# A graph attention layer and a graph sum layer in one pass: the end handled stripe by stripe, and V built by other engines

## What was changed

32 units of sums, those whose ring slots no load needs (HELD = 208 onward to the last stripe), are taken out of the main loop and run after its last `attend`; they alternate between two pairs of PSUM banks. The last stripe's softmax and norm go by the same `post` as every other stripe's, with VectorE's steps set between those additions. A unit's two additions become one. The last step per output group is one VectorE pass from PSUM with the ReLU and the division, and an addition on GpSimd. For V, column 64 of Wh holds the inverse of the row factors, so that one product makes the denominators too; the low halves of the first table are subtracted on VectorE and scaled on ScalarE (even groups) or GpSimd (odd groups). VectorE makes the masks of a unit ahead of the work on V. The first stripe's row of s is broadcast by a stationary operand of stride zero, and the first two units' transposes come before it.

```diff
+HELD = (NS * NC - SLOTS) * UC
+LAST_POST = {7: 2, 13: 5, 16: 6, 18: 7}
...
+        def low1_done(eng, c):
+
+            eng.wait_ge(sem("v_lo1_act"), c // 2 + 1)
+            after(eng, sem("v_lo1_pool"), (c + 1) // 2)
...
+        def pair(v):
+
+            return psA[:, 2:4] if v >= HELD and v % 2 else psL
+
         def sum_bank(v, i):

-            return psA[:, 2 + i] if v >= NU - US and v % 2 == 0 else psL[:, i]
+            return pair(v)[:, i]
...
-            pool.wait_ge(sem("i_s"), 1)
-            for b in range(B):
-                pool.tensor_scalar(diag[:, b], identf[:], s0[:, b:b + 1], 1.0, ALU.mult,
-                                   ALU.mult).then_inc(sem("i_diag"), 1)
...
-                pool.tensor_tensor(vt[c % 2][:, 1, :, 0:D], Wh[:, tiles, 0:D],
-                                   columns(ev2, tiles.start, tiles.stop, D), ALU.mult).then_inc(sem("v_t2"), 1)
+                pool.tensor_tensor(vt[c % 2][:, 1], Wh[:, tiles, 0:DX],
+                                   columns(ev2, tiles.start, tiles.stop, DX), ALU.mult).then_inc(sem("v_t2"), 1)
...
+                if c % 2:
+                    pool.wait_ge(sem("v_rest1"), c + 1)
+                    pool.tensor_scalar(V[:, tiles, DX:VW], vt[c % 2][:, 0], LOW, 1.0, ALU.mult,
+                                       ALU.mult).then_inc(sem("v_lo1_pool"), 1)
...
-                if s < NS - 1:
+                if s < NS:
                     post(s, k)
...
-                pool.wait_ge(sem("f_rdeg"), f + 1)
-                pool.tensor_scalar(rzero[:, tiles], rdeg[:, tiles], 0.0, 1.0, ALU.mult,
-                                   ALU.mult).then_inc(sem("f_rzero"), 1)
-                pool.wait_ge(sem("f_rzero"), f + 1)
-                pool.tensor_tensor(x1s[:, tiles, :], x1s[:, tiles, :], columns(rzero, tiles.start, tiles.stop, D),
-                                   ALU.add).then_inc(sem("f_x1"), 1)
+                pool.wait_ge(sem("f_mean"), f + 1)
+                pool.tensor_tensor(outs[:, tiles, :], outs[:, tiles, :], x1s[:, tiles, :],
+                                   ALU.add).then_inc(sem("f_out"), 1)
...
-            dve.tensor_scalar(rs1, rstd0, VMAX * LOW, None, ALU.mult).then_inc(sem("i_rs"), 1)
+            need("i_g", 5)
+            dve.tensor_scalar(rs1, rstd0, g_inv, None, ALU.mult).then_inc(sem("i_rs"), 1)
             need("i_ps_tm")
             dve.tensor_reduce(stT, psL[0:1, 1, 0:P], AX.X, ALU.max).then_inc(sem("i_stT"), 1)
+            need("i_rs", 2)
+            dve.reciprocal(Wh[:, :, D], rs1).then_inc(sem("i_unit"), 1)
...
             def add(v):

-                for i in range(2):
-                    ct = 2 * GT * (v % US) + GT * i
-                    dve.wait_ge(l2_done, 2 * v + i + 1)
-                    after(dve, added, 2 * (v - US) + i + 1)
-                    dve.tensor_tensor(acc[:, ct:ct + GT, :], acc[:, ct:ct + GT, :],
-                                      psL[:, i, 0:GW].rearrange("p (t w) -> p t w", w=HW),
-                                      ALU.add).then_inc(added, 1)
+                ct = 2 * GT * (v % US)
+                dve.wait_ge(l2_done, 2 * v + 2)
+                after(dve, added, 2 * (v - US) + 2)
+                held = acc[:, ct:ct + 2 * GT, :].rearrange("p (i t) w -> p i (t w)", i=2)
+                dve.tensor_tensor(held, held, pair(v)[:, :, 0:GW], ALU.add).then_inc(added, 2)
...
-                dve.tensor_scalar(buf[:, 1, :, D], e2[:, tiles], VMAX, None, ALU.mult).then_inc(sem("v_te2"), 1)
-                dve.tensor_scalar(buf[:, 0, :, D], e1[:, tiles], VMAX * LOW, None, ALU.mult).then_inc(sem("v_t1"), 1)
-                dve.tensor_tensor(buf[:, 0, :, 0:D], Wh[:, tiles, 0:D], columns(ev1, tiles.start, tiles.stop, D),
-                                  ALU.mult).then_inc(sem("v_t1"), 1)
...
-            def v_low(c):
-
-                tiles = slice(UT * c, UT * c + UT)
+                    low1_done(dve, c - 2)
+                dve.tensor_tensor(buf[:, 0], Wh[:, tiles, 0:DX], columns(ev1, tiles.start, tiles.stop, DX),
+                                  ALU.mult).then_inc(sem("v_p1"), 1)
...
+            def v_rest(c):
...
                 need("v_hi1", c + 1)
-                need("v_t1", 2 * c + 2)
-                dve.scalar_tensor_tensor(out=V[:, tiles, DX:VW], in0=V[:, tiles, 0:DX], scalar=-LOW,
-                                         in1=vt[c % 2][:, 0], op0=ALU.mult, op1=ALU.add).then_inc(sem("v_lo1"), 1)
-
+                need("v_p1", c + 1)
+                dve.tensor_tensor(buf[:, 0], buf[:, 0], V[:, tiles, 0:DX], ALU.subtract).then_inc(sem("v_rest1"), 1)
+
+            need("i_unit")
             v_part(0)
             below(0)
             below(1)
+            masks(0)
+            v_rest(0)
             v_part(1)
-            v_low(0)
-            masks(0)
...
-                if u > LAG:
+                if LAG < u <= HELD + LAG:
                     add(u - LAG - 1)
                 if u + 2 < NU:
                     below(u + 2)
+                if u + 1 < NU:
+                    masks(u + 1)
+                if u + 1 < NV:
+                    v_rest(u + 1)
                 if u + 2 < NV:
                     v_part(u + 2)
-                if u + 1 < NV:
-                    v_low(u + 1)
                 if u == 1:
                     row_factors()
-                if u + 1 < NU:
-                    masks(u + 1)
...
-            settle(len(due))
-
-            def last_add(v):
-
-                for i in range(2):
-                    ct = 2 * GT * (v % US) + GT * i
-                    need("l2_done", 2 * v + i + 1)
-                    need("added", 2 * (v - US) + i + 1)
-                    bank = sum_bank(v, i)
-                    dve.tensor_tensor(acc[:, ct:ct + GT, :], acc[:, ct:ct + GT, :],
-                                      bank[:, 0:GW].rearrange("p (t w) -> p t w", w=HW),
-                                      ALU.add).then_inc(added, 1)
+            for w in range(NU - US - HELD):
+                add(HELD + w)
+                if w in LAST_POST:
+                    post(NS - 1, LAST_POST[w])

...
-                    for v in (NU - US + 2 * f, NU - US + 2 * f + 1):
-                        last_add(v)
+                    add(NU - US + 2 * f)
+                    add(NU - US + 2 * f + 1)
...
-                    dve.tensor_tensor(outs[:, tiles, :], psA[:, (f - 1) % 2, :].rearrange("p (t d) -> p t d", t=8),
-                                      columns(rdeg, tiles.start, tiles.stop, D), ALU.mult).then_inc(sem("f_mean"), 1)
-                    need("f_mean", f)
-                    need("f_x1", f)
-                    dve.scalar_tensor_tensor(out=outs[:, tiles, :], in0=outs[:, tiles, :], scalar=0.0,
-                                             in1=x1s[:, tiles, :], op0=ALU.max, op1=ALU.add).then_inc(sem("f_out"), 1)
+                    dve.scalar_tensor_tensor(out=outs[:, tiles, :], in0=psA[:, (f - 1) % 2, :].rearrange("p (t d) -> p t d", t=8),
+                                             scalar=0.0, in1=columns(rdeg, tiles.start, tiles.stop, D),
+                                             op0=ALU.max, op1=ALU.mult).then_inc(sem("f_mean"), 1)
...
+                need("v_p1", c + 1)
+                act.activation(V[:, tiles, 0:DX], buf[:, 0], ACT.Copy).then_inc(sem("v_hi1"), 1)
...
+            def v_low(c):
+
+                tiles = slice(UT * c, UT * c + UT)
+                need("v_rest1", c + 1)
+                act.activation(V[:, tiles, DX:VW], vt[c % 2][:, 0], ACT.Copy, scale=LOW).then_inc(sem("v_lo1_act"), 1)
...
+                if u == 0:
+                    v_high(0)
                 below(u)
-                if u < NV:
+                if u == 0:
+                    v_low(0)
+                if 2 < u <= NV and u % 2:
+                    v_low(u - 1)
+                if 0 < u < NV:
                     v_high(u)
...
-            need("h2_ready", NS - 1)
-            need("i_alpha")
-            need("i_beta")
             scaled(NS - 1)
-            need("l_mn")
-            act.activation(p3, p2[:], ACT.Exp).then_inc(sem("l_exp"), 1)
+            for k in range(US - 2, US):
+                post(NS - 2, k)
+            for k in range(8):
+                post(NS - 1, k)
...
-            need("i_s")
-            need("i_UT", 2)
-            pe.transpose(psL[0:D, 0, 0:P], s0, identf[:]).then_inc(sem("i_ps_sT"), 1)
-            need("i_tm")
-            need("i_g", 1)
-            pe.transpose(psL[0:1, 1, 0:P], tm, identf[:]).then_inc(sem("i_ps_tm"), 1)
-            need("i_stT")
-            pe.matmul(psL[:, 1, 0:1], ones[0:1, :], stT, start=True, stop=True).then_inc(sem("i_ps_T"), 1)
-            need("i_diag", B)
-            for b in range(B):
-                last = pe.matmul(psA[:, 2, P * b:P * b + P], ones, diag[:, b], start=True, stop=True,
-                                 skip_group_check=True)
-            last.then_inc(sem("i_ps_s"), 1)
+            def row_of_s():
+
+                need("i_tm")
```

(79 more changed lines are left out.)

## The program it belongs to

```
def attention(h, adj, W, a):           # adj: 8192 x 8192 int32, about 16 ones a row
    Wh = h @ W                          # 8192 x 64
    e = leaky_relu((Wh @ a1)[:, None] + (Wh @ a2)[None, :], 0.2)
    att = softmax(where(adj > 0, e, -9e15), axis=1)
    return elu(att @ Wh)

def graph_sum(x, adj, U):
    deg = adj.sum(axis=0)
    agg = einsum('ji,jd->id', adj, x)   # the transposed adjacency
    return relu(agg @ U.T / deg[:, None])

x = x + attention(relu(layernorm(x)), adj, W, a)
x = x + graph_sum(relu(layernorm(x)), adj, U)
```

## Baseline

| | |
|---|---|
| median of 3 runs | 914.61 us |
| profiled execution, its time | 912.28 us |
| its span | 910.2 us |
| PE busy | 865.6 us (95%) |
| DVE busy | 754.6 us (83%) |
| ACT busy | 560.7 us (62%) |
| POOL busy | 306.7 us (34%) |
| chain that ended last | PE 87%, DVE 6%, issue 3%, ACT 1% |
| mean granted TensorE clock | 0.982 |

### Its profile

One profiled execution on the slowest core, in us unless ns is written; L12 is line 12 of the kernel. 1 busy time (PEld: TensorE's weight loads), 2 busy tenths in 40 slices (PEclk: granted clock), 3 DMA queues, 4 the chain that ended last, 5 costly groups with the idle time before them and its releaser, 6 DMA issues.

```text
span 910.2 us, 33898 instructions
## 1 busy us (share of the span) xinstructions
PE 865.6 (95%) x14676; PEld 856.7 (94%) x14676; DVE 754.6 (83%) x1548; ACT 560.7 (62%) x992; POOL 306.7 (34%) x571
## 2 busy tenths in 40 slices
PE   5678999999999999999999999999999999999696
PEld 5578999999999999999999999999999999999685
DVE  6897878888788888888887888888888878888787
ACT  4575786766576656766576656767675766666111
POOL 3564334342241324243342314243332413232022
PEclk9689999999999999999999999999999999999998
DMA  7999999797979979797969889797969799720133
GB/s 137 146 201 108 113 112 104 79 100 76 105 79 100 100 80 98 79 98 79 104 73 104 93 89 98 79 98 79 103 74 104 83 96 104 75 30 7 43 82 70
DMA packets 52021, 83.80 MB, mean 92 GB/s; under 512 B 10464, under 2 KB 18720, under 8 KB 51616
## 3 DMA queue, kind: packets, MB, share of 16 engines
q0 software_dynamic: 33792, 67.11, 75.3%
q1 hardware_dynamic: 16880, 13.47, 5.2%
q10 hardware_dynamic: 1200, 1.05, 0.4%
HBM read 278.73 MB, written 4.23 MB: 311 GB/s over the span
## 4 chain that ended last, share of the span: by engine, by line
PE 87%; DVE 6%; issue 3%; ACT 1%; POOL 0%; DVEq 0%; ACTq 0%; POOLq 0%
PE psA L943 49%; PE psL L965 23%; PE psT L924 12%; DVE sums L711 1%; ACT below L790 1%; DVE masks L538 1%; PE psL L910 1%; DVE sums L551 0%; DVE adj_ring L730 0%; DVE V L601 0%; DVE masks L542 0%; ACT att L801 0%; POOL p L296 0%; PE psA L901 0%; DVE adj_ring L722 0%
## 5 line engine op out<-in xcount | busy, mean ns | idle before, releaser
L790 ACT ACTIVATE below<-s_rows,t_column 128x512 int8<-128x512 f32 x768 | 485.1, 721 | 81.6 <-DVE masks L538 81.6
L943 PE MATMUL psA<-V,masks 128*128 128x130 f16 x8192 | 511.6, 221 | 10.9 <-DVE masks L542 10.9
L943 PEld LDWEIGHTS psA<-V,masks 128*128 128x128 fp8e4 x8192 | 479.8, 99 | 11.9 <-issue 10.9
L551 DVE TENSOR_TENSOR sums<-sums,psL 128x258 f32<-128x258 f32 x480 | 202.4, 423 | 112.4 <-PE psL L965 104.0
L965 PE MATMUL psL<-h,adj_ring 128*128 128x129 f16 x3968 | 266.9, 221 | 7.9 <-DVE sums L551 7.6
L965 PEld LDWEIGHTS psL<-h,adj_ring 128*128 128x128 fp8e4 x3968 | 236.5, 98 | 9.8 <-DVE sums L551 9.8
L538 DVE TENSOR_TENSOR masks<-psT,below 128x1024 uint16<-128x1024 uint16 x256 | 174.8, 683 | 13.3 <-PE psT L924 10.7
L542 DVE TENSOR_TENSOR masks<-psT,masks 128x1024 uint16<-128x1024 uint16 x256 | 176.9, 691 | 8.9
L924 PE MATMUL psT<-ident,adj_ring 128*128 128x128 bf16 x2048 | 157.7, 220 | 0.0
L211 POOL DMA_DIRECT2D adj_ring<-adj x64 | 50.7, 792 | 265.7 <-PE psL L965 247.0
L529 DVE TENSOR_SCALAR below<-s_rows,neg_t_column 128x512 int8<-128x512 f32 x256 | 137.5, 537 | 0.0
(11 more groups left out here) (160 smaller groups left out, 402.8 us busy)
## 6 DMA issues: line engine op xcount, KB each, us to landing
adj_ring<-adj POOLq DMA_DIRECT2D x64, 1024.0 KB, 15.1
s_rows<-s_dram SPq DMA_DIRECT2D x2, 1536.0 KB, 18.6
xb<-x SPq DMA_DIRECT2D x16, 128.0 KB, 7.7
x_dram<-xb SPq DMA_DIRECT2D x16, 128.0 KB, 3.1
out<-adj_ring SPq DMA_DIRECT2D x8, 256.0 KB, 2.6
adj_ring<-x SPq DMA_DIRECT2D x2, 512.0 KB, 5.9
adj_ring<-x ACTq DMA_DIRECT2D x2, 512.0 KB, 6.2
s_rows<-s_dram SPq DMA_DIRECT2D x1, 768.0 KB, 8.9
```

The source lines that it names most:

```text
L551: dve.tensor_tensor(acc[:, ct:ct + GT, :], acc[:, ct:ct + GT, :], psL[:, i, 0:GW].rearrange("p (t w) -> p t w", w=HW), ALU.add).then_inc(a ...
L790: last = act.activation(G[:, u % GB, q, :, l], srow[:, rows], ACT.Sign, bias=tcol[:, tile:tile + 1])
L943: last = pe.matmul(psA[:, b, VW * k:VW * k + VW], mask[:, q, b * P:b * P + P, l], V[:, tile, VP * k:VP * k + VW], start=(c == 0 and q == 0 ...
```

## Expected

TensorE was taken to set the pace in the long middle, so gains had to come from its idle time: 7.5 + 7 + 3 - 1 = 16.5 us off the span, giving 897 us by the median, between 889 and 905.

## Measured

Change in run time: -0.41%.

The kernel after takes 909.79 us (median of 20 runs, 906.27 to 910.82) against 913.85 us before (20 runs, 910.25 to 915.21): a ratio of 0.9959, with a 95% interval of 0.9949 to 0.9969. About 4 us were gained where about 17 had been forecast. The profiled execution has a span of 906.9 us against 910.2.

The account below looks back on a forecast made before the run.

Parts of the forecast that it names:

- the end: After the loop: held sums cover the last stripe's softmax and norm, 7.5 us gained; last loop limited by TensorE, some 7.
- the start: Before the first sums: masks first and less of V on VectorE remove waits like TensorE's 2.83 us; perhaps 3 gained.
- the last units without sums: Last 20 units of the main loop: without sums they leave ScalarE little room, 1 us lost.
- The loop: Long middle: TensorE sets the pace at 3.17 us per unit, masks finished 1.27 us early; no gain from moving work there.
- The rival that was named: Main loop: merged addition and post steps use up 1.27 us, 208 units lose 0.12 each; 922 us; slower by over 0.5%: 0.04.

## Looking back

### Why the prediction was wrong

The forecast was 897 us, by a gain of 16.5 us of the span: 14.5 from the end, 3 from the start, 1 lost in the last units without sums. Measured were 909.79 us, and the span fell by 3.3 us. The main cause of the shortfall is that VectorE's compare for a unit's last tile, 0.48 us when it runs alone, was held by GpSimd's instructions. In the loop it took 1.88 us at 13 stripes' ends, behind GpSimd's load and the first addition of the next stripe, which cost TensorE 6.8 us. In the start it took 8.15 us, behind a 7 us memset, which had held VectorE before too, but for less: in the pair of traces compared the kernel after lost 3.4 us more there than the kernel before (the stretch beside the memset took 21.95 against 18.55 us). With the load made to wait for the compare the kernel took 902.17 us, without the memset 901.63 us, and with both 895.41 us. That this last figure comes so near to the forecast is in part luck: leaving out the memset also takes away what it cost the kernel before, 4.5 to 6.7 us, which the forecast didn't count.

- The end, forecast at 14.5 us, was right: 15.4 us were gained. In three windows of 10 us TensorE is busy for 9.79 to 10.00 us, where it had been busy for 5.33 to 7.86. The last stripe's softmax and norm on GpSimd, estimated at 23 to 25 us, took 24.5 and are covered by the held sums, and from 875 to 895 us, in the output loop, TensorE is busy for 19.42 us of 20.
- The loop, forecast as unchanged, was wrong. The forecast took the 1.27 us between the finished masks and the next unit's first matmul as slack, reckoned only with the 0.3 us or so by which the merged addition is later, and kept every other duration fixed. The step that failed is that: the compare behind the addition doesn't have a fixed duration. Before, it started 0.03 us ahead of GpSimd's load and took 0.48 us; the merged addition put it 0.30 us behind the load's start, and it took 1.88 us, which with the 0.3 us is more than the slack. TensorE's unit became 0.52 us longer, 13 times, 6.8 us. The loss follows the merged addition: with two additions again in the loop the kernel took 902.07 us, and the merged addition alone made the kernel before slower, from 914.63 to 921.62 us.
- The rival that was named, a merged addition that uses up the slack, had the right place and the wrong mechanism: it reckoned 0.12 us for each of 208 units, 25 us, where the loss is one unit in 16, and hangs on what GpSimd does at that moment. With the merged addition as late as ever and only the load moved, the loss is gone.
- The start, forecast at 3 us gained, was wrong: the traces show no gain, and 3.15 us lost in the pair compared. The step that failed is that one wait was counted as if the rest stood still. The masks do stand ahead of V now and their wait of 2.83 us is gone, but the first unit starts 1.04 us later, behind ScalarE's scaling of V's low half, another unit waits 3.12 us for masks, and up to the ninth unit only 0.25 us are gained. Then VectorE reaches the memset with no compare in hand: TensorE waits 6.28 us, and the unit behind the wait takes 3.45 us in place of 1.98, at a mean granted clock of 0.77 between 80 and 95 us, so part of it at the lower of the two levels, 1.2 GHz (in that pair the stretch beside the memset takes 3.4 us more). How much of this is the change and how much one execution stays open: the kernel before with the merged addition, whose program is the old one up to the first sums, had them at 133.21 us, later than the 132.74 of the kernel after, where the first trace of the old start had them at 129.59.
- The last units without sums, forecast at 1 us, cost about 2: with the load moved and no memset, the loop is still 2.0 us longer than its work moved accounts for, and 0.92 us of that is one unit (3.18 us against 2.26) whose masks wait for ScalarE's part of the compare.

The trace of the kernel before had the sign: VectorE's records of 4.62 and 4.70 us beside the memset, and the load right beside the compare at the stripes' ends. Durations of single rows were carried over as if they were fixed.

The Trainium skill, "SBUF — State Buffer", section "Who interferes with whom", says that VectorE's `tensor_scalar` can run in a mode that uses the port pair it shares with GpSimd, and that whichever of the two issues first keeps the pair for its whole instruction while the other "fully blocks". This case's traces agree as far as the blocking goes: the compare, a `tensor_scalar`, ends 0.3 us after GpSimd's instruction does (248.28 against 247.98, and 83.57 against 83.28), whatever its own length. Which of the two issued first the records don't show, and that it is the port pair, no run here shows.

### What to carry to other kernels

An instruction that two engines can block each other on has no fixed duration: read its longest times beside what the other engine did, not its mean, before moving anything that comes ahead of it. When an addition or another step is merged, ask which events it shared with another engine's start and who now comes first; a wait that puts the harmless one second may cost nothing, as the load that waited here. A long memset on GpSimd is best kept off a stretch in which VectorE feeds TensorE: without it the kernel before took 907.65 us in place of 913.24, and the kernel after 901.63 in place of 909.79. Before a start or an end is judged by the difference of two traces, a second trace of the same program tells how far two executions lie apart.

### What the runs showed of the hardware

- A blocked instruction shows no idle time ahead of it: its own record is stretched (0.48 us alone; 0.69 us beside a load alone, at 233.73; 1.88 us beside a load with an addition right behind it; 8.15 us beside the memset). In the list of waits TensorE waits for the masks, and nothing names GpSimd.
- Not all of VectorE's work is held: during the memset in the kernel before, the masks, with one operand in PSUM, took 0.69 us, as elsewhere, while the `tensor_scalar` behind them was held for 4.62 us. The Trainium skill, "SBUF — State Buffer", section "Who interferes with whom", says that a VectorE instruction with at most one input in SBUF, outside the modes that use the shared port pair, does not contend with GpSimd. The 0.69 us agree.
- The order of records is no proof of who came first: in the kernel after, the compare that was held by the memset has a record that begins 0.86 us before the memset's. Without the memset it took 0.48 us at the same place behind GpSimd's loads, and that decided it.
- A block of this kind makes the time of one program scatter: with the same instructions up to there, the memset held VectorE for 4.62 us in one execution and for 6.64 us in another. The first sums came 3.6 us apart, and 2.2 us of that lie beside the memset (20.77 against 18.55 us).
